# A token router split by image and laid into the stages beside it

### What does this kernel compute?

```python
# h: (2, 4097, 256); hn = layernorm(h)
weights = hn @ wr + br
_, idx = top_k(weights, 2048)
sel_idx = idx[:, :2047]
sel = take(hn, sel_idx)
y = gelu(sel @ w1 + b1) @ w2 + b2          # 256 -> 1024 -> 256
y = y * take(weights, sel_idx)
h = h + hn + zeros.at[sel_idx].set(y)
```

### What was edited?

The router stage is gone; its work is cut into small jobs for one image each. The first image's jobs run in the steps of the second image's retrieval (selection from step 36 of 64, first gathers at steps 63 and 65, on the same engines); its base additions and stores run there too, the last nine additions in unit 0 of the feed-forward. The second image's jobs run in units 0 to 2, its base additions one to a hidden block in units 1 to 4. The loops of the retrieval's second half and of the feed-forward are written out. Candidates come from a table of constants, scaled down by 32 each round, so that narrowing takes two instructions; the one-hot rows `at_row` are made by 33 small instructions in bf16 for an image in the place of one large one; `found` is made on GpSimd. Buffers move to where memory is free. The product `prod` now has two slots in place of four.

```diff
-        router(nc, g, a, out)
+    def compare(r):
+        cand = place_c[:, C_CAND + r * NCAND:C_CAND + (r + 1) * NCAND]
+        done(V.tensor_tensor(ge, now(r).unsqueeze(1).to_broadcast([P, NCAND, COLS]), cand.unsqueeze(2).to_broadcast([P, NCAND, COLS]), ALU.is_ge))
+    def count_up(r):
+        V.tensor_reduce(f["cnt"], ge, AX_X, ALU.add).then_inc(f["sums_wanted"], 1)
+    def narrow(r):
+        dve.wait_ge(f["sums_ready"], r + 1)
+        done(V.scalar_tensor_tensor(out=f["over"], in0=ps[:, 0:NCAND], scalar=float(ROUTED), in1=place_c[:, C_UNIT + r:C_UNIT + r + 1].to_broadcast([P, NCAND]),
+                                    op0=ALU.is_ge, op1=ALU.mult, accum_out=f["taken"][:, r:r + 1]))
+        if r + 1 < ROUNDS:
+            V.scalar_tensor_tensor(out=x[:, (r + 1) % 2], in0=now(r), scalar=f["taken"][:, r:r + 1], in1=d[:, r + 1],
+                                   op0=ALU.subtract, op1=ALU.add).then_inc(f["sums_read"], 1)
+            dve.wait_ge(f["sums_read"], r + 1)
+    def rows(part):
+        third = COLS // 3
+        for c in range(part * third, (part + 1) * third):
+            n = V.tensor_scalar(at_row[:, c, :], g["iota_b"], f["row_of"][:, c:c + 1], None, ALU.is_equal)
+        n.then_inc(f["rows_ready"], 1)
...
+    # route_tensor
+    def count(r):
+        pe.wait_ge(f["sums_wanted"], r + 1)
+        nc.tensor.matmul(ps[:, 0:NCAND], ones, f["cnt"], start=True, stop=True).then_inc(f["sums_ready"], 1)
...
+def add_base(nc, act, g, f, i):
+    if i % UNIT == 0:
+        act.wait_ge(f["shift_ready"], 1)
+        act.wait_ge(g["rows_stored"][f["b"]], stores(f["b"]))
+    t, c = (CLS, 0) if i == TPB else (f["b"] * TPB + i, 1 + i)
+    tile = g["h"][:, t * DIM:(t + 1) * DIM]
+    nc.scalar.activation(tile, tile, ACT.Identity, bias=f["shift"][:, c:c + 1], scale=f["scale"][:, c:c + 1]).then_inc(f["base_ready"], 1)
...
     # retrieval, GpSimd
+                    if s == ROWS:
+                        route_marks(nc, pool, g, f)
+                    if s == SPOTS:
+                        gather(nc, pool, g, f, g["f_h"], 0)
+                    if s == SPOTS + 2:
+                        gather(nc, pool, g, f, g["f_h"], 1)
...
     # retrieval, TensorE, ahead of the output product of the step
+                    r = (s - ROUND_FROM) // 2 - 1
+                    if 0 <= r < ROUNDS and (s - ROUND_FROM) % 2 == 0:
+                        job["count"](r)
...
     # retrieval, VectorE, at the end of the step
+                    if s >= ROUND_FROM and r < ROUNDS:
+                        if not odd and r:
+                            find["narrow"](r - 1)
+                        if not odd:
+                            find["compare"](r)
+                        else:
+                            find["count"](r)
+                            if r + 1 < ROUNDS:
+                                find["digit"](r + 1)
...
     # feed-forward
+        JOBS = {(0, 3): 0, (0, 5): 1, (0, 7): 2, (0, HALF_WAY): 3, (1, 1): 4, (1, 3): 5, (1, 5): 6, (1, 7): 7, (1, HALF_WAY): 8, (2, 1): 9, (2, 7): 10}
...
     # feed-forward, VectorE: the job that answers to TensorE's of block c + 1
                     for c in range(FC):
+                        if u == 0 and 0 < c < ROUNDS:
+                            find["digit"](c)
+                        if u == 2 and 2 <= c < 5:
+                            find["rows"](c - 2)
+                        route((u, c + 1))
                         low_hid(u, c)
...
     # feed-forward, ScalarE
                         if c:
                             high_hid(u, c - 1)
+                        if u == 0:
+                            add_base(nc, act, g, g["route"][0], 24 + c)
+                            if c == FC - 1:
+                                add_base(nc, act, g, g["route"][0], TPB)
+                        elif u <= TPB // FC:
+                            add_base(nc, act, g, f, (u - 1) * FC + c)
...
     # feed-forward, TensorE
                     for c in range(FC):
+                        route((u, c))
                         if c >= RING:
                             pe.wait_ge(gelu_done, u * FC + c + 1 - RING)
```

More of the change, by code:

```diff
@@ L50, with unit_of @@
 C_BASE = C_LOW + COLS
-NPLACE = C_BASE + B * PACK
+DIGIT, ROUNDS = 4, 8
+RADIX = 2 ** DIGIT
+NCAND = RADIX - 1
+C_CAND = C_BASE + B * PACK
+C_UNIT = C_CAND + ROUNDS * NCAND
+NPLACE = C_UNIT + ROUNDS
+def unit_of(r):
+    return 2.0 ** (-(DIGIT + 1) * r)
 def after(eng, sem, value):
@@ L931, in _, with retrieval @@
                     n.then_inc(sums_ready, 1)
-def retrieval(nc, g, a):
+def retrieval(nc, g, a, out):
     with ExitStack() as ctx:
@@ L960, in retrieval @@
         ps_kq, ps_s, ps_o0, ps_o1, ps_state, ps_yt, ps_w = g["bank"][0:7]
+        rows = out.rearrange("b t d -> (b t) d")
         ps_o = (ps_o0, ps_o1)
@@ L969, in retrieval, with order @@
         SPLIT = FW // SPLIT_STEPS
-        def order(eng, step, split=None, split_from=0):
+        FOUND = TPB + LAGS
+        ROUND_FROM = FOUND + 4
+        TIES, PLACES = ROUND_FROM + 2 * ROUNDS + 1, ROUND_FROM + 2 * ROUNDS + 2
+        ROWS, SPOTS = PLACES + 2, PLACES + 5
+        def order(eng, step, extra=None):
             for s in range(1 + LAGS):
                 step(0, CLS, s, 1, None, s % 4)
[L974 to L989, removed]
+            for s in range(2 * LAGS):
+                step(1, 0, s, NPAIR, 0, s % 4)
+            with eng.Fori(2 * LAGS // 4, TPB // 4) as r:
+                for i in range(4):
+                    step(1, 0, r * 4 + i, NPAIR, 0, i)
+            for s in range(TPB, NPAIR + LAGS):
+                step(1, 0, s, NPAIR, 1 if s < NPAIR else B, s % 4)
+                if extra:
+                    extra(s)
         def states(t, b):
@@ L1014, in _ @@
                 sp.wait_ge(h_done, 1)
                 for b in range(B):
[L1016 to L1026, removed]
+                    sp.dma_start(g["rows"][b * SEQ:b * SEQ + 1, :], h[0:1, CLS * DIM:NT * DIM]).then_inc(g["rows_stored"][0], 16)
@@ new lines, in _ @@
+                with sp.Fori(0, GROUPS) as i:
+                    keep_rows(0, i)
+                for part, name, k in ((ffn_raw[:, 0:KC * FH], "ffn_w1", KC), (ffn_raw[:, KC * FH:FW], "ffn_w2", FC)):
+                    sp.dma_start(part.rearrange("p (k n) -> p k n", k=k), a[name].rearrange("(k p) n -> p k n", p=P)).then_inc(ffn_loaded, 16)
+                keep_rows(1, 0)
+                for i in range(3):
+                    store_base(nc, sp, g, rows, 0, i)
+                for i in range(1, 6):
+                    keep_rows(1, i)
@@ L1028, in _ @@
+                store_base(nc, sp, g, rows, 0, 3)
+                keep_rows(1, 6)
+                for i in range(4, 6):
+                    store_base(nc, sp, g, rows, 0, i)
+                keep_rows(1, 7)
             @block.gpsimd
             def _(pool):
+                g["last_row"] = pool.to_reg(B * SEQ - 1)
                 def wide(column):
@@ L1102, in step @@
                         x.then_inc(yt_ready, 1)
+                    if isinstance(s, int) and b:
+                        route(s)
                     if live(s, 4, n):
@@ L1145, in split, with extra @@
                     nc.scalar.activation(ffn_hl[:, HI, bass.ds(i * SPLIT, SPLIT)], ffn_raw[:, bass.ds(i * SPLIT, SPLIT)], ACT.Copy).then_inc(ffn_high, 1)
-                order(act, step, split, HIGH_FROM)
+                def extra(s):
+                    if HIGH_FROM <= s < HIGH_FROM + SPLIT_STEPS:
+                        split(s - HIGH_FROM)
+                    if s == FOUND + 1:
+                        route_root(nc, act, f)
+                    for lo in (FOUND + 2, HIGH_FROM + SPLIT_STEPS):
+                        if lo <= s < lo + 6:
+                            for i in range(2):
+                                add_base(nc, act, g, f, 2 * (s - lo) + i + (12 if lo > HIGH_FROM else 0))
+                order(act, step, extra)
             @block.vector
@@ new lines, in extra @@
+                def extra(s):
+                    r, odd = divmod(s - ROUND_FROM, 2)
+                    if s == FOUND:
+                        dve.wait_ge(moments_done, 1 + TPB)
+                        find["moments"]()
+                    if s == FOUND + 2:
+                        find["weights"]()
+                    if s == FOUND + 3:
+                        find["keys"]()
+                    if s >= ROUND_FROM and r < ROUNDS:
[7 more added lines that the diff above has]
+                                find["digit"](r + 1)
+                    if s == ROUND_FROM + 2 * ROUNDS:
+                        find["narrow"](ROUNDS - 1)
+                        find["threshold"]()
+                    if s == TIES:
+                        find["ties"]()
+                    if s == PLACES:
+                        find["ranks"]()
+                    if s == PLACES + 1:
+                        find["places"]()
+                    if ROWS <= s < ROWS + 3:
+                        find["rows"](s - ROWS)
```

(119 more changed lines are left out.)

380 lines of the change are left out of this document (174 added, 206 removed).

### What does the profiler show before the change?

One profiled execution on the slowest core, in us unless ns is written; L12 is line 12 of the kernel. 1 busy time (PEld: TensorE's weight loads), 2 busy tenths in 40 slices (PEclk: granted clock), 3 DMA queues, 4 the chain that ended last, 5 costly groups with the idle time before them and its releaser, 6 DMA issues. The chain is left out here.

```text
span 1118.7 us, 30329 instructions
## 1 busy us (share of the span) xinstructions
PE 991.1 (89%) x10635; PEld 872.7 (78%) x10635; DVE 744.3 (67%) x2039; ACT 628.4 (56%) x1570; POOL 476.2 (43%) x838
## 2 busy tenths in 40 slices
PE   6899999999769999999999499999991139999996
PEld 5778888888559999999999378888870129999995
DVE  5989999999717766666665636656668845565542
ACT  5657777777534444555454545555658226676552
POOL 4668888888752222322222034444630042323311
PEclk9989999999989999999999679999995559999998
DMA  7101010010000000000000001122116211111100
GB/s 206 35 26 31 28 33 28 28 33 8 2 1 1 1 0 0 0 0 0 0 1 1 9 9 50 37 81 89 57 38 219 101 54 34 46 39 43 42 29 19
DMA packets 44219, 40.84 MB, mean 37 GB/s; under 512 B 4948, under 2 KB 41464, under 8 KB 44152
## 3 DMA queue, kind: packets, MB, share of 16 engines
q1 hardware_dynamic: 41080, 31.57, 8.8%
q0 software_dynamic: 3072, 8.39, 2.3%
HBM read 18.97 MB, written 20.98 MB: 36 GB/s over the span
## 5 line engine op out<-in xcount | busy, mean ns | idle before, releaser
L734 ACT ACTIVATE hid<-bank,enc_b 128x256 f32<-128x256 f32 (+1 forms) x231 | 109.2, 473 | 59.8 <-PE bank L80 59.8
L78 PE MATMUL bank<-xn_t,enc_w 128*128 128x256 f32 (+1 forms) x462 | 133.4, 289 | 1.5 <-DVE xn_t L617 1.5
L80 PE MATMUL bank<-xn_t,enc_w 128*128 128x256 f32 (+1 forms) x462 | 129.6, 281 | 0.0
L79 PE MATMUL bank<-xn_t,enc_w 128*128 128x256 f32 (+1 forms) x462 | 129.5, 280 | 0.0
L404 POOL TENSOR_TENSOR V<-V 128x512 f32<-128x512 f32 x64 | 82.8, 1293 | 60.1 <-DVE V L325 55.6
L695 POOL TENSOR_TENSOR e_agg<-e_agg,eps 128x2 f32<-128x2 f32 (+1 forms) x33 | 9.1, 276 | 199.9 <-DVE e_agg L602 199.9
L78 PEld LDWEIGHTS bank<-xn_t,enc_w 128*128 128x128 f32 x462 | 88.1, 191 | 7.4 <-issue 5.5
L447 ACT ACTIVATE V<-bank 64x128 f32<-64x128 f32 x256 | 69.5, 272 | 43.1 <-PE bank L284 36.0
L80 PEld LDWEIGHTS bank<-xn_t,enc_w 128*128 128x128 f32 x462 | 88.2, 191 | 0.0
L79 PEld LDWEIGHTS bank<-xn_t,enc_w 128*128 128x128 f32 x462 | 88.0, 190 | 0.0
L1476 POOL DMA_INDIRECT out<-f_res,idx x32 | 31.8, 994 | 131.2 <-DVE f_res L1550 126.3
(11 more groups left out here) (328 smaller groups left out, 3304.0 us busy)
## 6 DMA issues: line engine op xcount, KB each, us to landing
V<-in_x_t SPq DMA_DIRECT2D x64, 128.0 KB, 2.2
rows<-h SPq DMA_DIRECT2D x16, 512.0 KB
out<-h SPq DMA_DIRECT2D x16, 512.0 KB
ffn_raw<-in_ffn_w SPq DMA_DIRECT2D x2, 1024.0 KB, 7.9
th<-in_enc_w SPq DMA_DIRECT2D x1, 896.0 KB, 5.9
V<-in_qkv_w SPq DMA_DIRECT2D x3, 256.0 KB, 4.0
f_h<-rows,idx POOLq DMA_INDIRECT x32, 2.8
out<-f_res,idx POOLq DMA_INDIRECT x32, 2.4
```

The costliest lines, as they stand in the source:

```text
L78: nc.tensor.matmul(out, lhs[HI], rhs[HI], start=start, stop=False)
L79: nc.tensor.matmul(out, lhs[HI], rhs[LO], start=False, stop=False)
L80: return nc.tensor.matmul(out, lhs[LO], rhs[HI], start=False, stop=stop)
L734: nc.scalar.activation(hid[:, c, 0:n], ring[c % RING][:, 0:n], ACT.Gelu, bias=b1[:, c:c + 1]).then_inc(gelu_done, 1)
```

### How long did it take before?

| | |
|---|---|
| time, median of 3 runs | 1118.15 us (1117.36 to 1119.8) |
| the profiled execution's own time | 1120.51 us |
| its span | 1118.7 us |
| busy in the span | PE 991.1, DVE 744.3, ACT 628.4, POOL 476.2 us |
| 780 to 820 us (retrieval, second image), busy of 40 | PE 40.0, DVE 24.9, ACT 25.1, POOL 25.4 |
| 862 to 880 us (router), busy of 18 | PE 4.0, DVE 13.8, ACT 13.2, POOL 0 |
| 880 to 900 us (router), busy of 20 | PE 3.2, DVE 16.4, ACT 0, POOL 0 |
| 960 to 1000 us (feed-forward), busy of 40 | PE 40.0, DVE 20.1, ACT 24.3, POOL 16.1 |

### Faster or slower?

Run time went down by 1.6%.

The changed kernel takes 1099.07 us (median; 1098.44 to 1102.0) against 1117.76 us of the kernel before in the same runs: ratio 0.9837, 95% interval 0.982 to 0.9854, faster by 1.6%. The profiled execution's span is 1096.6 us, against 1118.7. All times are of executions at the kernel's usual clock; one of four of the kernel with the spots half-way took 1175.28 us at a mean granted clock of 0.823 and is left out.

A forecast was written before the change was run, and what follows sets the result against it. TensorE was taken to bound the kernel on both sides of the router, and VectorE's chain in the router. The terms summed as 1118 - 67 + 12 + 13 + 8 = 1084 us, range 1068 to 1098.

The forecast's parts named there:

- 67 us of the gap go: Between retrieval and feed-forward: of 77.7 us with almost no TensorE work, 10 us remain and 67 us go.
- The retrieval gives back 12 us: Second image's retrieval: about 36 us of added VectorE work over 28 steps slightly overruns, with TensorE's count products; 12 us lost.
- The second selection gives back 13 us in the feed-forward: Units 0 to 2: 36 us of VectorE, mostly in hidden blocks, with TensorE's counts waiting in order; 13 us lost.
- The base additions give back 8 us: Feed-forward hidden blocks: one ScalarE addition each makes a block 0.34 us late; five units give 8 us.
- Slower if both selections lie open: In-order coupling makes VectorE serial with TensorE: about 75 us paid back against 67, for 1126 us; chance of slower 0.03.

The follow-up runs named there:

- the kernel with the spots half-way: Changed kernel with the second image's 33 spot products moved from ahead of unit 2's hidden block 7 to the middle of its output products; 1104.42 us, ratio 0.9872.

### Why was the prediction right on the direction and 15 us off?

**Main cause of the outcome.** The kernel got 1.6% faster because the gap of 77.7 us with nearly no TensorE work, the router between retrieval and feed-forward, shrank to 14.05 us. The gain is only 18.7 us, and not the 34 forecast, because 44.3 us come back in the two stages beside, most of it where the router's work now stands: VectorE, which carried the router in the gap, falls behind there and TensorE waits for it. In the feed-forward the second image's selection costs 18.3 us: with it left out there, the kernel took 1081.06 us. The retrieval lasts 16.8 us longer by the traces, after 2.7 us are set aside by which the profiled executions differ before the change acts; no run leaves the first image's selection out, so its share in that is read from the trace. The rest is base additions, the start of the feed-forward and slightly slower hidden blocks.

**"67 us of the gap go."** Right in kind; 63.6 went. The handover was put at 2 us and took 5.8 (from TensorE's last product, 852.2, to the first statistics, 858.0): the barrier waits for GpSimd, which issues eight gathers 1.3 us apart until 855.5. With unit 1's four gathers moved behind the barrier the kernel took 1094.67 us, 3.8 us less by the ratios, and VectorE's statistics started 0.4 us after its last work. The term was mis-sized by 3.4 us.

**"The retrieval gives back 12 us."** Mis-sized: 16.8. The estimate set 36 us of VectorE's work against 1.1 us free in each of 28 steps. The work is less than that, 28.9 us by the traces, and the 34.7 us in which VectorE was free there before would have held it. But it does not lie evenly: the eight rounds cost only 3.9 us, and the steps from 57 on cost 11.1. There VectorE has ties, ranks and the one-hot rows (1.9 to 2.8 us of these in a step where about 1.1 us was free), and GpSimd stands 2.50 us in its order for VectorE's tile marks; TensorE then waits 2.65 us, and its clock is granted at 0.50 for 3.4 us after. Moving GpSimd's marks one and two steps later moved the wait to VectorE's mask (2.43 us) and brought the kernel to 1097.11 us; from step 35 on the traces differ by 0.7 us. The products on TensorE, put at 5 us, take about 3 (an estimate from the starts in the trace: 0.14 for each count, 0.7 and 0.5 for ties and ranks, 0.8 for the spots).

**"The second selection gives back 13 us in the feed-forward."** This is the term with the largest error among the costs that were put too low: 18.3 us by the run without it. Here too the work is less than was put down, 26.3 us of VectorE and not 36, and costs more. The mechanism named, TensorE's counts waiting in order for VectorE, is a part of it: with the eight count products and their waits left out, and all of VectorE's work kept, only 3.7 us went, and TensorE waited 4.55 us at the next transposition instead. Moving the spot products of unit 2 to a later place moved TensorE's 5.04 us wait too (4.48 us, for normalised rows) and made the kernel slower, at 1104.42 us, as the next gather came late. So the place at which TensorE asks for VectorE's results is the smaller part, and the backlog of VectorE the larger; no run takes VectorE's work alone away, with TensorE's products kept, so its share is argued from these two. The trace agrees: 13.2 us of VectorE in a unit of 23.7 became 20 to 22 us. Its free time of 10.5 us in a unit lies to one half, 5.1 us, in the 10.9 us of the hidden blocks and to the other in the output products, but only two of the eleven jobs stand in the latter. In units 1 and 2 VectorE's work in the hidden blocks went from 5.8 to 11.1 and 14.6 us, more than the 10.9 us that the blocks took. The estimate also left out the clock. Two stretches of 6.8 and 6.9 us at 0.50 follow the two long waits, with TensorE busy 5.80 and 4.91 us in them; products that stand 0.43 us apart there stand 0.23 apart at full clock, so the stretches cost about 5 us (an estimate from these rows).

The Trainium skill, page "TensorE: Matmul & The Clock Gate", Part 1, says that the default state of the clock is throttled and that activity releases it; the traces agree so far that they show two levels only, 0.50 and 1.00 of full speed (1.2 and 2.4 GHz), and the lower one in the stretches that the waits open.

**"The base additions give back 8 us."** Too much. The working took ScalarE's idle 0.15 us in a block as all that is free, which makes each activation 0.34 us late. But busy times of ScalarE's instructions overlap: back to back, the next starts 0.58 us after an activation and 0.52 after a copy, so that 0.26 us of a block's 1.36 were free, and with the addition's 0.49 the activations stand 1.58 us apart in units 3 and 4, 0.22 more than before. A unit then pays 0.9 us and not 1.7: with the second selection left out, units 1 to 4 lasted 24.95 us each and unit 5, which has no additions, 24.05. With the selection there, its waits hide even that in units 1 and 2: with the second image's additions moved to the ends of the units, where ScalarE idles, units 3 and 4 lasted 0.9 us less each and units 1 and 2 together 0.1. The kernel took 1098.33 us, 1.5 us less and within the interval; the traces have 1.8. What the additions in unit 0 cost was not measured by itself.

**Put at nothing.** The forecast has no term for two more costs. Hidden blocks are 1.40 us apart and not 1.36, which is 1.9 us over six units. And with the second selection left out, the stretch from the first hidden product to unit 1's first activation still lasts 4.2 us longer than before; it holds the first image's last additions and the second image's moments and weights, and what each of them costs stays open.

**"Slower if both selections lie open."** It did not come to that: in the feed-forward 26.3 us of VectorE's work cost 18, about two thirds.

**The sum.** The forecast of 1084 us is short of 3.4 us in the handover, 4.8 in the retrieval and 6.5 in the feed-forward (27.5 against 13 and 8): 14.7 of the 15 us that were missing. That the 9.4 us which the feed-forward gives back beside the selection come near the 8 put down for the additions is luck, as the additions are only a part of them.

### What carries over to other kernels?

When work moves from a gap into a full stage, count it against the free time of its engine in those very steps, and in the busiest of them, not against the stage's average: 28.9 us of work in 34.7 us of free time still cost 16.8 here. If one engine is over-full for a few steps, moving the point at which another engine waits for it mostly moves the wait. Before a barrier, let no engine issue what is needed only well behind it.

### What did the runs show of the hardware?

- Short waits inside a dense stage cost clock. After waits of 4.85 and 5.04 us TensorE ran at granted clock 0.50 for 6.8 and 6.9 us, after one of 2.65 us for 3.4 us. Hidden blocks' products of 512 columns stand 0.43 us apart at 0.50 (869.42 and 869.85 us) and 0.23 at 1.00 (873.05 and 873.28).
- One large instruction against many small ones: the one-hot rows of an image took VectorE 4.55 us in one instruction of 4224 elements from fp32, and 33 instructions of 128 elements in bf16 take 5.6 us in the feed-forward (three times 1.87); in the retrieval the three elevens took 2.80, 2.53 and 1.87 us. The Trainium skill, page "VectorE: DVE Perf Modes", section on the errata of SBUF-source operations, says that each instruction pays a fixed extra latency, so many small tiles pay it many times; the trace agrees in direction, with 0.17 us from one to the next or 1.33 ns for an element against 1.08 in the large one, though operation and element type differ as well.
- Gathers by indirect DMA leave GpSimd 1.3 us apart, for 128 rows of 1 KB each.
- Hidden blocks stand 1.40 us apart in units 5 to 7 of the changed kernel, which have no job, no addition and full clock, against 1.36 before. It is there too with the second selection left out and with the additions moved. The buffers of the stage lie elsewhere than before and its loop is written out; which of these it is, or another, was not tried.
